# Layer normalisation of two of four chunks moved into the experts' stretch, and a new order of the last chunk's output work

## The edit

In the experts' stretch: the inverse square root of chunks 0 and 1 is computed on VectorE by a start value from the bits and three Newton steps (12 small operations, spread over the program steps, no square root on ScalarE); ScalarE makes the four diagonal matrices of a chunk (`diag`); two new entries `rs` in `order` spread them by a product on TensorE; and the normalised halves of chunks 0 and 1 (`xg`, `xn_hi`, `xn_lo`) are made between the units of the last expert group. As the halves live in the tile WBOT, the LoRA product's operand BSC moves to the room of two of the weight buffers, of which 9 are left. Behind the experts: the projections of chunks 0 and 1 stand among the sums of the fourth chunk; chunks 2 and 3 follow; the inverse root of the second half uses the same 12 operations. `prep_fw` moves from the experts' stretch to behind the normalisation, its transposes go in between the products for v, and the low halves of its weights come behind the rotation (`sin`) on VectorE. In the last chunk: the maximum of the scores (`negative_max(3)`) stands ahead of the gathering of product 42 instead of behind it, product 45 is issued one step later, products 46 and 47 follow weighings 0 and 4 instead of 2 and 5, and the gatherings 44 to 47 stand behind weighings 1, 4, 7 and 10.

```diff
--- before.py
+++ after.py
...
@@ -202,11 +202,11 @@
...
-        slots = [RA[:, 1536 * i:1536 * i + 1536] for i in range(9)] + [RC[:, 3072 + 1536 * i:4608 + 1536 * i] for i in range(2)]
+        slots = [RA[:, 1536 * i:1536 * i + 1536] for i in range(9)]
...
-        BSC = WBOT[:, :]
+        BSC = RC[:, 3072:5120]
...
@@ -224,6 +224,9 @@
             if g:
                 ex[6:6] = [("var", g - 1, 0)]
                 ex[4:4] = [("mean", g - 1, 0)]
+            if g == 3:
+                ex[3:3] = [("rs", 1, 0)]
+                ex[2:2] = [("rs", 0, 0)]
             order += ex
...
+            def rstd(c, bank):
+                q.wait_ge("diag", c + 1)
+                e.matmul(bank[:, :], ONES[:, :], SQ[:, cc(c)], start=True, stop=True).then_inc(S("rstd"), 1)
...
+            def project(name, c):
+                q.wait_ge("xn", c + 1)
+                q.wait_ge("prep", PREP["aw"])
+                if name == "base":
+                    q.wait_ge("q", 4)
+                else:
+                    q.wait_ge({"u0": "base", "u1": "u0"}[name], c + 1)
+                w = PROJ[name][0]
+                for n, (wp, xp) in enumerate(SPLIT):
+                    t = e.matmul(BK[4 + c][:, :], AW16[:, wp, w:w + 128], XH[:, xp, cc(c)], start=(n == 0), stop=(n == 2))
+                t.then_inc(S(name + "mm"), 1)
+
+            q.wait_ge("gated", UNITS)
...
             weff(0)
             mean(3, BK[0])
-            for c in range(1, 4):
-                weff(c)
+            weff(1)
+            project("base", 0)
             var(3, BK[1])
-            for c in range(4):
...
-                q.wait_ge("weff", 4)
-                if c >= 2:
-                    q.wait_ge("xg", c - 1)
-                e.matmul(BK[2 + c % 2][:, :], ONES[:, :], BSW[:, cc(c)], start=True, stop=True).then_inc(S("rstd"), 1)
-
...
+            project("base", 1)
+            weff(2)
+            q.wait_ge("cent", 4)
+            rstd(2, BK[0])
+            q.wait_ge("var", 4)
+            rstd(3, BK[1])
+            weff(3)
+            for name in ("u0", "u1"):
+                for c in range(2):
+                    project(name, c)
+            for name in ("base", "u0", "u1"):
+                for c in (2, 3):
+                    project(name, c)
+            q.wait_ge("prep", PREP["th"])
+            q.wait_ge("xg", 3)
+            e.matmul(BK[0][:, 0:128], pk2("WqT"), ATT[:, 1, :], start=True, stop=True).then_inc(S("ret_amm"), 1)
+
+            def turn_ffn(i):
+                q.wait_ge("prep", PREP["fq"])
+                q.wait_ge("u1", i + 1)
+                for kk in range(3):
+                    t = e.transpose(BK[4 + i][:, 128 * kk:128 * kk + 128], FW[:, 3 * i + kk, :], pk1("ident"))
+                t.then_inc(S("fwt"), 1)
 
 
             q.wait_ge("prep", PREP["bv"])
             for t2 in range(8):
                 bk = t2 % 4
-                q.wait_ge(*(("fw_lo", bk + 1) if t2 < 3 else ("xg", 4) if t2 == 3 else ("v", t2 - 3)))
+                if t2 == 5:
+                    for i in range(3):
+                        turn_ffn(i)
+                q.wait_ge(*(("ret_a", 1) if t2 == 0 else ("xg", 4) if t2 == 1 else ("weff", 4) if t2 < 4 else ("v", t2 - 3)))
                 for h in range(2):
                     o = BK[bk][:, 256 * h:256 * h + 256]
                     for n, (wp, xp) in enumerate(SPLIT):
...
@@ -729,9 +742,10 @@
 
 
             attend(3, 0)
-            for n in (43, 44, 45):
-                output(n)
+            output(43)
+            output(44)
             attend(3, 1)
+            output(45)
             attend(3, 2)
 
             def weighed_output(e1, b):
@@ -744,8 +758,8 @@
             for e1 in range(12):
                 for b in range(4):
                     weighed_output(e1, b)
-                if e1 in (2, 5):
-                    output(46 + (e1 == 5))
+                if e1 in (0, 4):
+                    output(46 + (e1 == 4))
             for b in range(4):
                 for e1 in range(12, 16):
                     t = weighed_output(e1, b)
...
 
+            def diag(c):
+                q.wait_ge("root", ROOT if c < 2 else 2 * ROOT)
+                q.wait_ge("varmm", c + 1)
+                for t_ in range(4 * c, 4 * c + 4):
+                    t = e.activation(SQ[:, bb_(t_)], pk1("ident"), ACT.Copy, scale=LNS[:, t_:t_ + 1])
+                t.then_inc(S("diag"), 1)
+
+            def xn_hi(c):
+                q.wait_ge("xg", c + 1)
+                e.activation(XH[:, 0, cc(c)], QT[:, cc(c)], ACT.Identity, bias=col("ln_b")).then_inc(S("xn_hi"), 1)
+
             for k in range(NU + 3):
+                if k + 1 < NU and order[k + 1][0] == "rs":
+                    diag(order[k + 1][1])
+                if k < NU and order[k - 1][0] == "rs":
+                    xn_hi(order[k - 1][1])
                 if k in idx:
                     u = idx[k]
                     if SHARED <= u + 2 < UNITS:
...
-            q.wait_ge("norm0", 1)
-            e.activation(SM[:, 18:20, :], SM[:, 16:18, :], ACT.Sqrt).then_inc(S("norm_sqrt"), 1)
             e.activation(RQ[:, 8:9], ONES[:, 0:1], ACT.Silu)
-            for c in range(4):
-                q.wait_ge("xg", c + 1)
-                q.wait_ge("weff", 4)
-                e.activation(XH[:, 0, cc(c)], dT[:, cc(c)], ACT.Identity, bias=col("ln_b")).then_inc(S("xn_hi"), 1)
-            for _, b, dst, name in PROJ:
-                for c in range(4):
-                    q.wait_ge(name + "mm", c + 1)
-                    e.activation(dst[:, cc(c)], BK[4 + c][:, :], ACT.Silu, bias=col(b), scale=1.0 / AS).then_inc(S(name), 1)
...
+            def project(name, c):
+                _, b, dst = PROJ[name]
+                q.wait_ge(name + "mm", c + 1)
+                e.activation(dst[:, cc(c)], BK[4 + c][:, :], ACT.Silu, bias=col(b), scale=1.0 / AS).then_inc(S(name), 1)
+
+            project("base", 0)
+            project("base", 1)
+            diag(2)
+            diag(3)
+            project("u0", 0)
+            xn_hi(2)
+            project("u0", 1)
+            xn_hi(3)
+            for c in range(2):
+                project("u1", c)
+            for name in ("base", "u0", "u1"):
+                for c in (2, 3):
+                    project(name, c)
+            q.wait_ge("ret_amm", 1)
+            e.activation(ATT[:, 2, :], BK[0][:, 0:128], ACT.Copy).then_inc(S("ret_a"), 1)
             for t2 in range(8):
                 q.wait_ge("vmm", t2 + 1)
                 q.wait_ge("var", 4)
                 e.activation(VT[:, 2 * t2:2 * t2 + 2, :], BK[t2 % 4][:, :].rearrange("p (t f) -> p t f", t=2), ACT.Silu, scale=1.0 / AS).then_inc(S("v"), 1)
+            for i in range(3):
+                q.wait_ge("fwt", i + 1)
+                rows = BK[4 + i][:, 0:384].rearrange("p (k n) -> p k n", k=3)
+                e.activation(FW16[:, 0, 3 * i:3 * i + 3, :], rows, ACT.Copy, scale=WS).then_inc(S("fw_hi"), 1)
...
+            def inverse_root(a, b):
+
+                v, y, h = SMF[:, 224 + a:224 + b], SMF[:, 544 + a:544 + b], SMF[:, 256 + a:256 + b]
+                ts(v, v, 1e-30, None, ALU.max).then_inc(root.next(), 1)
+                yield
+                then(root)
+                ts(y.bitcast(I32), v.bitcast(I32), -0.5, 1597463007.0, ALU.mult, ALU.add).then_inc(root.next(), 1)
+                yield
+                for _ in range(3):
+                    then(root)
+                    tt(h, y, y, ALU.mult).then_inc(root.next(), 1)
+                    yield
+                    then(root)
+                    stt(h, h, -0.5, v, ALU.mult, ALU.mult).then_inc(root.next(), 1)
+                    yield
+                    then(root)
+                    stt(y, h, 1.5, y, ALU.add, ALU.mult).then_inc(root.next(), 1)
+                    yield
+                then(root)
+                ts(y, y, 1e12, None, ALU.min).then_inc(root.next(), 1)
+                assert root.n % ROOT == 0
+                yield
+
+            def xg(c, bank):
+                q.wait_ge("rstd", c + 1)
+                q.wait_ge("sq", c + 1)
+                stt(QT[:, cc(c)], QT[:, cc(c)], col("ln_g"), bank[:, :], ALU.mult, ALU.mult).then_inc(S("xg"), 1)
+
+            def xn_lo(c):
+                q.wait_ge("xn_hi", c + 1)
+                stt(XH[:, 1, cc(c)], QT[:, cc(c)], col("ln_b"), XH[:, 0, cc(c)], ALU.add, ALU.subtract).then_inc(S("xn"), 1)
+
+            first_half = iter(())
+
             ahead = routing()
...
@@ -1152,6 +1223,11 @@
                         centred(a, BK[2 * (k % 3)])
                     elif kind == "var":
                         variance(a, BK[2 * (k % 3)])
+                        if a == 1:
+                            q.wait_ge("var", 2)
+                            first_half = inverse_root(0, 8)
+                    elif kind == "rs":
+                        xg(a, BK[2 * (k % 3)])
                     else:
                         u = idx[k]
                         if SHARED <= u + 2 < UNITS:
...
```

(123 more changed lines are left out.)

7 lines of the change are left out of this document (removed).

## What the kernel has to compute

```python
def layer_0_experts(x, cond):          # top 2 of 8 experts by sequence, plus a shared one
    out = sum(w[e] * gemma_mlp(x, gate[e], up[e], down[e]) for e in top2)
    return out + gemma_mlp(x, shared_gate, shared_up, shared_down)

def layer_0_attention(q):              # q is the experts' output
    mu, var = q.mean(-1), q.var(-1)
    xn = (q - mu) / sqrt(var + 1e-5) * ln_g + ln_b
    u = silu(xn @ Wu.T + bu)           # 256 features: u0, u1
    v = silu(xn @ Wv.T + bv)           # 256 features
    base = silu(xn @ Wb.T + bb)        # 128 features
    quad_q, quad_k = rope(base * qqw + qqb), rope(base * qkw + qkb)
    ...                                # attention on quad_q, quad_k, v; gated by u

def lpbq_dequant(w):                   # feed-forward weights, 4 bit, in blocks of 32
    s = max(abs(w_block)) / 7
    return clip(round(w / s), -8, 7) * s

def layer_1_ffn(x):                    # x: (n, c)
    ...
    attn = softmax(q @ k.T / sqrt(h))
    o = attn @ v
    z = einsum('ne,nh->enh', w, o)     # w: router weights of 16 experts
    return einsum('enh,ehc->nc', z, o_proj)
```

## The kernel as it stood

| | us |
|---|---|
| time, median of 3 runs | 525.38 (525.24 to 525.73) |
| the profiled execution's own time | 525.76 |
| its span in the profile | 524.0 |
| PE busy | 452.0 (86%) |
| DVE busy | 411.5 (79%) |
| ACT busy | 240.8 (46%) |
| POOL busy | 52.4 (10%) |

### Profiler output for the unedited kernel

One profiled execution on the slowest core, in us unless ns is written; L12 is line 12 of the kernel. 1 busy time (PEld: TensorE's weight loads), 2 busy tenths in 40 slices (PEclk: granted clock), 3 DMA queues, 4 the chain that ended last, 5 costly groups with the idle time before them and its releaser, 6 DMA issues.

```text
span 524.0 us, 9085 instructions
## 1 busy us (share of the span) xinstructions
PE 452.0 (86%) x3554; PEld 317.1 (61%) x3554; DVE 411.5 (79%) x837; ACT 240.8 (46%) x405; POOL 52.4 (10%) x69
## 2 busy tenths in 40 slices
PE   2999978999799988500499999999999999999987
PEld 1448968999247853200179985566656555565577
DVE  6879999895775748999844467946798999999776
ACT  5669636553382128895444473334323412432110
POOL 2050000000074004500072000000000000000000
PEclk9999989999899998855599996999999999999979
DMA  7991967930063003403330000029941100000000
GB/s 212 419 407 36 323 251 244 316 108 1 1 176 147 1 1 114 127 0 120 120 92 1 2 1 0 2 61 356 396 155 52 52 6 11 7 5 6 6 6 26
DMA packets 20498, 57.20 MB, mean 109 GB/s; under 512 B 2612, under 2 KB 5047, under 8 KB 20327
## 3 DMA queue, kind: packets, MB, share of 16 engines
q1 hardware_dynamic: 20016, 56.51, 31.1%
q10 hardware_dynamic: 438, 0.11, 0.1%
HBM read 54.41 MB, written 1.15 MB: 106 GB/s over the span
## 4 chain that ended last, share of the span: by engine, by line
PE 70%; DVE 22%; issue 5%; ACT 2%; DMA 0%; DVEq 0%
PE bk L660 15%; PE bk L668 8%; PE bk L705 5%; PE bk L371 5%; DVE QS L1277 5%; PE bk L366 4%; PE bk L393 4%; PE bk L742 3%; PE bk L601 2%; DVE RC L1030 2%; DVE XT L1509 2%; PE bk L555 2%; PE bk L477 1%; PE bk L486 1%; PE bk L514 1%
## 5 line engine op out<-in xcount | busy, mean ns | idle before, releaser
L660 PE MATMUL bk<-X,RB 128*128 128x512 f16 x384 | 95.1, 385 | 0.0
L951 ACT ACTIVATE X<-RA 128x512 f16<-128x512 f32 x64 | 40.1, 629 | 104.7 <-DVE RA L1536 82.0
L1509 DVE SCALAR_TENSOR_TENSOR XT<-bk,WK,XT 128x128 f32<-128x128 f32 x192 | 67.1, 350 | 8.4 <-PE bk L705 3.2
L660 PEld LDWEIGHTS bk<-X,RB 128*128 128x128 f16 x384 | 36.7, 99 | 44.4 <-issue 4.7
L668 PEld LDWEIGHTS bk<-RB,X 128*128 128x128 f16 x768 | 48.9, 99 | 15.4 <-issue 0.6
L668 PE MATMUL bk<-RB,X 128*128 128x128 f16 x768 | 54.0, 221 | 0.0
L371 PE MATMUL bk<-X,RC 128*128 128x128 f16 x768 | 48.7, 221 | 1.9 <-DVE RC L1030 1.7
L371 PEld LDWEIGHTS bk<-X,RC 128*128 128x128 f16 x768 | 46.1, 99 | 3.8 <-issue 3.0
L1497 DVE TENSOR_TENSOR X<-RA,X 128x512 f16<-128x512 f32 x64 | 43.9, 685 | 1.8 <-ACT X L951 1.8
L795 ACT ACTIVATE WK<-bk 128x512 f32<-128x512 f32 x48 | 28.6, 596 | 29.3 <-PE bk L371 20.4
L705 PE MATMUL bk<-RB,RA 128*128 128x512 f16 x144 | 38.8, 380 | 0.3 <-DVE XT L1509 0.3
(11 more groups left out here) (300 smaller groups left out, 814.4 us busy)
## 6 DMA issues: line engine op xcount, KB each, us to landing
RA<-in_wx SPq DMA_DIRECT2D x27, 768.0 KB, 5.8
RC<-expert_weights SPq DMA_DIRECT2D x22, 256.0 KB, 6.1
X<-in_w SPq DMA_DIRECT2D x8, 512.0 KB, 3.6
RC<-in_wx SPq DMA_DIRECT2D x5, 768.0 KB, 6.0
RC<-in_w SPq DMA_DIRECT2D x8, 384.0 KB, 4.1
STG<-in_w SPq DMA_DIRECT2D x6, 384.0 KB, 6.6
WBOT<-expert_weights SPq DMA_DIRECT2D x8, 256.0 KB, 6.8
STG<-expert_weights SPq DMA_DIRECT2D x6, 256.0 KB, 9.0
```

The lines of the kernel that those rows point to most:

```text
L660: t = e.matmul(BK[m][:, :], P16[:, wp, wo:wo + 128], ZH[:, n % 4, xp, :], start=(e1 == 0 and i == 0), stop=(e1 == 15 and i == 2))
L951: e.activation(ZH[:, r, 0, :], zf[r], ACT.Copy).then_inc(S("z_hi"), 1)
L1509: stt(XT[:, bb_(t_)], bank_o(n)[:, bb_(i)], RW[:, t_, e1:e1 + 1], XT[:, bb_(t_)], ALU.mult, ALU.add).then_inc(S("acc"), 1)
```

## Timing with the edit

Run time went down by 1.0%.

The changed kernel takes 519.22 us (median of 4 runs, 518.41 to 519.62), the kernel before on the same chip 525.31 us (524.01 to 525.73). The ratio is 0.9898, with a 95% interval of 0.9878 to 0.9918: 1.0% faster, where 520.2 us was forecast. The two profiled executions lie 7.35 us apart (525.76 and 518.41 us; spans 524.0 and 516.6), so about 1.3 us of what the two traces differ by is not in the medians.

The account below looks back on a forecast made before the run. Each stretch is bound otherwise: TensorE paces the routed experts, VectorE where the quantisation stands. 525.4 - 0.8 (experts) - 2.4 (behind them) - 2.3 (last chunk) = 519.9 us, taken as 520.2, range 517.6 to 523.4.

Parts of the forecast that it names:

- Quantisation: Routed experts: moving VectorE's seven weight quantisation operations (6.1 us) away gives back 3.5 us; TensorE had idled 3.21 us.
- Early normalisation: Last expert group: two spreading products cost 1.7 us on TensorE, and about 8 us of VectorE work 1.0 us of stall.
- The walk behind the experts: Behind the experts: new order walked to the end of v at 162.7 instead of 165.06 us, a gain of 2.4 us.
- the inverse root stays as long: Behind the experts: the root still takes as long as before, 12 operations of about 0.2 us.
- the price of a spreading product: Last expert group: each of two spreading products costs 0.86 us on TensorE, the price of one in the chain.
- The rotation ends just in time: Behind the experts: VectorE's rotation, now after 6.1 us of quantisation, ends just in time for the key products.
- Nine weight buffers in place of eleven: Experts: nine buffers still leave about four units, 9.2 us, between issue and need, against 5.6 us of landing.
- Last chunk: Last chunk: maximum ahead of one gathering starts weighings 1.5 us sooner, idle before gatherings mostly vanishes; sum -2.3 us.

## Afterwards

### Why the prediction was right, and where its sizes were off

The time was forecast at 520.2 us with a range of 517.6 to 523.4, and 519.22 us was measured (before: 525.31 us). The direction and the size hold. That the total came so close is in part luck: of the terms below one was 1.0 us too small and two were 0.7 us too good, and these errors cancel in part.

**The main cause.** The gain comes from two of the three parts. (Times on other chips stand beside the kernel before on the same chip, 524.44 or 525.28 us.) The quantisation of the feed-forward weights, 6.1 us of VectorE work, no longer stands between the expert units: with it alone put back, the kernel took 524.11 us against 524.44 us, so the gain was gone; with it moved, but the normalisation of all chunks behind the experts and the last chunk as before, the kernel took 521.34 us against 525.28 us. The new order of the last chunk gave about 2 us: with the old order put back alone the kernel took 521.25 us, and with the new order but the quantisation and the normalisation in their old places 523.27 us against 525.28 us. The early normalisation gave nothing that shows: with it undone the kernel took 519.28 us against 524.44 us. By the ratios the quantisation's move is worth 4.4 us with the early normalisation in place and 2.7 us without it, a difference that the intervals do not tell from zero.

**Quantisation: the mechanism right, the term too small.** The prediction gave 3.5 us back in the experts' stretch, near the 3.21 us for which TensorE stood idle. The stretch was 4.5 us longer (91.01 against 86.52 us) with the quantisation put back. The missing 1 us fits the clock behind the idle time, which the forecast left out: in the trace of the kernel before, TensorE was granted 1.00 while it stood idle and 0.66 and 0.64, a mix of the 2.4 and the 1.2 GHz level, in the two stretches behind (columns: stretch, its length, busy us of PE, PEld, DVE, ACT, POOL, granted clock, DMA share, GB/s):

```profile
68.70:72.00 3.30, 0.09 (x2) 0.04 (x1) 3.27 (x5) 0.00 (x0) 0.00 (x0) 1.00 0.93 349
72.00:74.60 2.60, 2.60 (x10) 2.07 (x11) 2.60 (x4) 0.00 (x0) 0.00 (x0) 0.66 0.36 151
74.60:76.90 2.30, 2.30 (x27) 2.24 (x26) 2.27 (x4) 0.45 (x1) 0.00 (x0) 0.64 0.34 93
```

With the quantisation put back, a down product took 1.91 us there and an up product 2.03 us, where 1.11 and 1.50 us are the rule: 1.3 us together. The Trainium skill says the same in "TensorE: Matmul & The Clock Gate", section "What's actually happening": the array's clock is gated to half when it has been idle and released by activity; these rows agree. The fall of the clock in the last chunk, below, came without such an idle time.

**Early normalisation: the balance right.** The prediction charged 2.7 us in the experts' stretch (1.7 for two spreading products, 1.0 for stalls of VectorE) and took 2.4 us behind it. Undoing it showed 3.4 us in the stretch and 3.8 us behind, a balance of -0.4 us in place of +0.3. In the stretch, the two products were busy for 1.02 us each, near the 0.86 us forecast. TensorE's waits for VectorE in the last expert group were 0.30, 0.25 and 0.64 us, 1.2 us together and none with the normalisation undone; some 0.5 us of the 3.4 no row names. ScalarE makes the diagonals (1.27 us for four) in front of the next weights' conversion, for which VectorE then waited 0.17 us; that this reached TensorE is not shown. The timeline of the kernel after:

```profile
103.38 1.50 PE L374 MATMUL bk<-X,RC 128*128 128x128 f16 x24 [0.30 <-DVE RC L1067]
103.61 1.27 ACT L805 ACTIVATE WK<-PK1T,SM 128x128 f32<-128x128 f32 x4
...
105.67 1.02 PE L415 MATMUL bk<-WK,ONES 128*128 128x512 f32 x2
...
105.86 1.23 DVE L1067 SCALAR_TENSOR_TENSOR RC<-RA,RC 128x1024 f16<-128x1024 f32 x1 [0.17 <-ACT RC L789]
...
109.70 1.02 PE L415 MATMUL bk<-WK,ONES 128*128 128x512 f32 x2
...
116.35 1.51 PE L374 MATMUL bk<-X,RC 128*128 128x128 f16 x24 [0.25 <-DVE RB L1241]
...
120.48 1.51 PE L374 MATMUL bk<-X,RC 128*128 128x128 f16 x24 [0.64 <-DVE RB L1241]
```

**The walk behind the experts: 0.7 us too good.** 34.43 us were measured where 33.7 us were walked (36.1 - 2.4). Its terms are not on record one by one, so which of them failed is known only in part; three things that the prediction says or leaves out went otherwise. First, it held that the inverse root stays as long. From VectorE's copy of the last variance sums to the first spreading product it was 3.1 us before (134.53 to 137.61) and 4.2 us after (131.45 to 135.66). Second, it has no wait in front of v, and there is one of 0.81 us: the small product whose copy on ScalarE v waits for stood ahead of most projections before and stands directly ahead of v now. All seven traces with this order have that wait, at 0.81 or 0.82 us.

```profile
131.45 0.16 DVE L1182 TENSOR_SCALAR SM<-bk 128x4 f32<-128x4 f32 x1 [0.61 <-PE bk L407]
...
149.24 0.52 PE L489 MATMUL bk<-AW,WBOT 128*128 128x256 f16 x3 [0.81 <-ACT ATT L868]
```

Third, it names 0.86 us as the price of a spreading product. That holds between the expert units, but behind them the four pieces of two such products took 3.69 us in the kernel before and 3.63 us after, 1.8 us a product, because TensorE comes to them from 3 us of idling and runs them at the lower level. The chain of the kernel before shows the 3.69 us; whether the walk used it is not on record. Together the three are more than 0.7 us, so something else in the walk was too dear; what, stays open. The granted clock of the two stretches in the kernel after:

```profile
132.90:135.60 2.70, 0.04 (x1) 0.00 (x0) 1.69 (x8) 1.43 (x6) 2.70 (x7) 1.00 0.65 151
135.60:139.30 3.70, 3.64 (x5) 1.55 (x6) 0.75 (x1) 1.09 (x4) 3.70 (x10) 0.54 0.17 38
```

**The rotation ends just in time: right.** With the change the key products started with no wait for VectorE; with the normalisation put back, and so a later quantisation, they waited 0.90 us, and with the quantisation back between the expert units as well they did not wait.

**Nine weight buffers in place of eleven: right.** In the kernel after, one conversion waited 0.4 us for weights in the whole stretch.

**Last chunk: right in the timed runs, short in the traces.** 2.3 us were forecast, for a maximum of the scores ahead of one gathering and for fewer waits among the weighings; the timed runs show 2.0 to 2.2 us, the two traces 3.6 us. The parts of the trace are the forecast's: 1.4 us from the earlier maximum, and 1.2 us from weighings without idle time in front of the gatherings. The remaining 0.9 us, which the forecast left out, is the clock again: the eight matmuls with V took 2.08 us before and 1.16 us after. First the kernel before, then the kernel after, by stretches:

```profile
497.60:499.60 2.00, 1.25 (x4) 0.56 (x4) 1.82 (x7) 1.58 (x7) 0.00 (x0) 0.98 0.12 36
499.60:501.80 2.20, 2.08 (x8) 1.78 (x8) 0.40 (x3) 0.00 (x1) 0.00 (x0) 0.50 0.00 1
```

```profile
492.40:494.40 2.00, 1.89 (x7) 0.77 (x7) 1.75 (x6) 1.56 (x7) 0.00 (x0) 1.00 0.00 0
494.40:495.70 1.30, 1.16 (x8) 0.97 (x8) 0.57 (x4) 0.00 (x0) 0.00 (x0) 1.00 0.00 0
```

All three traces of the old order had the fallen clock and all five with the earlier maximum the full one. One of the five had output product 45 put back ahead of the transposes of the softmax, out of the gap before the matmuls with V; so the clock does not hang on that product filling the gap, as I had first thought. Which part of the new order keeps the clock was not taken apart further. Whether the timed executions of the old order had the fallen clock too stays open: of the two kernels with the old order and the late quantisation, the profiled executions took 523.41 and 523.47 us and the other six 520.9 to 521.4 us, with a mean granted clock of 0.938 to 0.941 against 0.934 and 0.931.

### What to carry to other kernels

Before moving a block of work, ask which engine has room in the place where it goes: the 6.1 us of quantisation cost 4.5 us between products that VectorE feeds, and 0.1 us behind the normalisation, where TensorE has work of its own (more, when the normalisation is late too and the rotation has to wait); the normalisation moved the other way, into a stretch that was already full, and gave back 3.4 of its 3.8 us there. In this kernel idle time of TensorE near 3 us cost more than its length, so look at the granted clock behind such a wait before pricing it, and read the price of a product from the row in that very place. And in an in-order queue, put what waits for another engine behind what is ready: in the traces one product moved back by one place cost 0.8 us, and a product whose result is copied by ScalarE cost 0.8 us where it came to stand directly ahead of its user.

### What the runs showed of the hardware that was not expected

- After idling 3.2 us in the experts' stretch TensorE was granted 0.66 and 0.64; after 3.1 us (before) and 2.7 us (after) of idling behind the experts 0.54. In the last chunk before the change it fell to 0.50 after a stretch without one long gap: it was busy 1.25 us of the 2.0 us just before, and the idle times named in its timeline there were 0.32, 0.56 and 0.69 us. With 1.89 of 2.0 us busy it kept 1.00, but so it did in the kernel with product 45 put back, where one gap was 1.12 us.
- GpSimd's rotation products (128x128) took 0.45 us, also beside the quantisation's first operation on VectorE, a reduction, but 0.94 to 1.65 us beside its four wide elementwise operations, which were slowed as well (1.56 us for the multiplication that took 1.35 us between the expert units). The timeline of the kernel after:

```profile
146.04 0.45 POOL L1665 TENSOR_SCALAR RA<-RA,ROPE 128x128 f32<-128x128 f32 x1
146.14 1.56 DVE L1135 TENSOR_TENSOR RB<-RB,SM 128x1152 f32<-128x1152 f32 x1
...
146.47 1.55 POOL L1665 TENSOR_SCALAR X<-RA,ROPE 128x128 f32<-128x128 f32 x1
...
148.00 0.94 POOL L1665 TENSOR_SCALAR RA<-RA,ROPE 128x128 f32<-128x128 f32 x1
```

  The Trainium skill, "GPSIMD Engine Reference", section "8. Key points", says that GpSimd shares its SBUF interfaces with VectorE and names instructions with two SBUF inputs as a case of contention; the 1.55 us beside the two-input multiplication agrees; the 0.94 us stood beside an operation with one input.
